# The masks of windowed attention scores as eight small products in place of two full ones

**Profiler page.** One profiled execution on the slowest core, in us unless ns is written; L12 is line 12 of the kernel. 1 busy time (PEld: TensorE's weight loads), 2 busy tenths in 40 slices (PEclk: granted clock), 3 DMA queues, 4 the chain that ended last, 5 costly groups with the idle time before them and its releaser, 6 DMA issues. The chain is left out here.

```text
span 1865.5 us, 77485 instructions
## 1 busy us (share of the span) xinstructions
PE 1705.1 (91%) x32320; PEld 1257.1 (67%) x32320; DVE 1585.5 (85%) x2633; ACT 1244.1 (67%) x1900; POOL 1322.4 (71%) x845
## 2 busy tenths in 40 slices
PE   2666678999999999999999999999999999999985
PEld 1555446767777777777777777777777777777764
DVE  3455588989999999999999999999999999999982
ACT  2564546667676777767677776767677676767763
POOL 2111177788787878878787887878788787878860
PEclk9698989999999999999999999999999999999996
DMA  4000012212122221222222121222222122221211
GB/s 130 1 1 1 1 35 68 67 46 71 43 68 71 58 59 49 65 65 58 64 58 59 53 78 49 58 64 52 68 56 70 50 58 66 62 53 37 65 41 47
DMA packets 90279, 101.08 MB, mean 54 GB/s; under 512 B 33394, under 2 KB 48368, under 8 KB 89968
## 3 DMA queue, kind: packets, MB, share of 16 engines
q1 hardware_dynamic: 90224, 100.29, 20.5%
HBM read 20.54 MB, written 1.05 MB: 12 GB/s over the span
## 5 line engine op out<-in xcount | busy, mean ns | idle before, releaser
L928 POOL TENSOR_TENSOR rnorm<-ssm,minus_half 128x16 f32<-128x16 f32 x192 | 601.5, 3140 | 8.1 <-DVE ssm L1220 8.1
L1430 PE MATMUL slot<-wqkv,xsT 128*128 (+1 forms) x1152 | 573.3, 608 | 22.3 <-DVE x L1278 15.9
L921 POOL TENSOR_TENSOR qk<-qk,qk_sin 128x1024 f32<-128x1024 f32 x192 | 453.2, 2361 | 127.0 <-DVE qk_sin L1203 127.0
L1430 PEld LDWEIGHTS slot<-wqkv,xsT 128*128 128x128 f32 x1152 | 194.8, 192 | 139.5 <-issue 103.5
L1229 DVE TENSOR_TENSOR qk<-qk,rnorm 128x1024 f32<-128x1024 f32 x192 | 236.9, 1234 | 35.6 <-POOL qk L921 21.8
L1195 DVE TENSOR_TENSOR qk<-slot,rot_l 128x1024 f32<-128x1024 f32 x192 | 234.0, 1219 | 23.0 <-PE slot L1430 11.3
L1203 DVE TENSOR_TENSOR qk_sin<-slot,rot_l 128x1024 f32<-128x1024 f32 x192 | 233.1, 1214 | 0.0
L1213 DVE TENSOR_REDUCE ss<-squares 128x16 f32<-128x1024 f32 x192 | 227.9, 1187 | 0.0
L1486 PEld LDWEIGHTS slot<-PT,Vw 64*64 64x64 f32 x9216 | 191.3, 136 | 48.8 <-issue 48.8
L1498 PEld LDWEIGHTS slot<-wo,oT 128*128 128x128 f32 x1536 | 188.0, 193 | 46.9 <-issue 39.1
L1081 ACT ACTIVATE PT<-slot 128x1024 f32<-128x1024 f32 x96 | 98.1, 1022 | 175.5 <-PE slot L1466 175.5
(11 more groups left out here) (140 smaller groups left out, 3236.8 us busy)
## 6 DMA issues: line engine op xcount, KB each, us to landing
Vw<-V SPq DMA_DIRECT2D x384, 128.0 KB, 2.3
Vw<-V SPq DMA_DIRECT2D x384, 64.0 KB, 2.0
wqkv<-in_L_ffn_Wqkv SPq DMA_DIRECT2D x30, 256.0 KB
wo<-in_L_ffn_Wo SPq DMA_DIRECT2D x24, 128.0 KB
xs<-x SPq DMA_DIRECT2D x48, 56.0 KB
qk<-in_L_attn_x SPq DMA_DIRECT2D x4, 512.0 KB, 4.3
w<-in_L_ffn_W SPq DMA_DIRECT2D x6, 341.0 KB, 3.0
wqkv<-in_L_ffn_Wqkv SPq DMA_DIRECT2D x1, 1536.0 KB
```

Source lines behind the costliest of these rows:

```text
L921: pool.tensor_tensor(out=qk[:, b, which, :], in0=qk[:, b, which, :], in1=qk_sin[:, which, :], op=ALU.add).then_inc((uq_done, uk_done)[whic ...
L928: pool.tensor_tensor(out=rnorm[:, b, h], in0=ssm[:, b, h], in1=minus_half[:, h], op=ALU.pow).then_inc((rq_done, rk_done)[which], 1)
L1430: mm = pe.matmul(at[:, BANK * h:BANK * h + BANK], xsT[:, b * P:(b + 1) * P], w, start=True, stop=True)
```

**Timings so far.**

| | before |
|---|---|
| time, median of 3 runs | 1867.25 us (1863.71 to 1871.95) |
| profiled execution: its time, its span | 1867.34 us, 1865.5 us |
| TensorE products busy | 1705.1 us, 91% |
| TensorE weight loads busy | 1257.1 us, 67% |
| VectorE busy | 1585.5 us, 85% |
| ScalarE busy | 1244.1 us, 67% |
| GpSimd busy | 1322.4 us, 71% |

**Reference program.**

```python
def local_attention(q, k, v):                  # w = 32
    bq, bk, bv = (t.reshape(b, h, nw, w, d) for t in (q, k, v))
    bk2, bv2 = (look(bk), look(bv))            # previous window and own: 64 keys
    mask = (it < jb) | (it > jb + w) | (jb == -1)
    sim = jnp.einsum('bhwie,bhwje->bhwij', bq, bk2) * QK_SCALE
    sim = jnp.where(mask, -jnp.finfo(sim.dtype).max, sim)
    attn = jax.nn.softmax(sim, -1)
    return jnp.einsum('bhwij,bhwje->bhwie', attn, bv2)
```

**Patch.** The two mask products of a stage, each with the identity of 128 by 128, become eight, each with 64 rows by 32 columns of the identity: one for each window `w` and bank `e`, in the array tiles that the scores use. Each still streams 512 columns. The part that depends on the pair's number is kept to the first window of tile `b` = 0; its mask is copied by ScalarE once a pair into a fixed tile, `edge_band`. Since the identity's rows now start at `HD * e`, the special mask is also laid out in rows 64 to 95. A semaphore increment on TensorE's queue stands ahead of the products.

```diff
-    first = inside & ((j >= WIN) | (np.arange(P)[:, None] >= WIN))
+    first = inside & ((j >= WIN) | (np.arange(P)[:, None] % HD >= WIN))
...
+        edge_band = sb("edge_band", [P, KEYS], BF16)
...
+        scores_go = sem("scores_go")
...
                 def k_edge(p, b):
 
                     after(act, kT_ready, 2 * p + b)
+                    if b == 0:
+                        act.activation(edge_band[:, :].unsqueeze(1), band[:, bass.ds(p % BP, 1), :], ACT.Copy)
                     act.activation(kT[:, b, :, 0:WIN], kT[:, 1 - b, :, P:P + WIN], ACT.Copy,
                                    scale=keep[:, bass.ds(p % BP, 1)] if b == 0 else 1.0).then_inc(edge_ready, 1)
...
                     pe.wait_ge((kT_ready, qbd_ready)[b], 2 * p + b + 1)
-                    m = band[:, bass.ds(p % BP, 1), :] if b == 0 else band[:, BP - 1:BP, :]
-                    for e in range(2):
-                        pe.matmul(at[:, BANK * e:BANK * e + BANK].rearrange("p (h k) -> p h k", h=HP), ident_b[:, :],
-                                  m.to_broadcast([P, HP, KEYS]), start=True, stop=False, skip_group_check=True)
+                    pe.sem_inc(scores_go)
+                    for w in range(NW):
+                        for e in range(2):
+                            rws = slice(HD * e, HD * e + HD)
+                            src = HD * e + WIN * (w % 2)
+                            m = edge_band[rws, :].unsqueeze(1) if b == 0 and w == 0 else band[rws, BP - 1:BP, :]
+                            pe.matmul(at[WIN * w:WIN * w + WIN, BANK * e:BANK * e + BANK].rearrange("p (h k) -> p h k", h=HP),
+                                      ident_b[rws, src:src + WIN], m.to_broadcast([HD, HP, KEYS]),
+                                      start=True, stop=False, skip_group_check=True)
```

**Effect.** Faster: a run takes 0.73% less time than it did.

The changed kernel takes 1855.14 us, the median of 5 runs (1850.35 to 1858.33), against 1867.25 us: 12.1 us less, a ratio of 0.9927 with a 95% interval of 0.9900 to 0.9955. The profiled execution took 1850.91 us, with a span of 1849.1 us; it was among the two fastest of the five.

The account below looks back on a forecast made before the run. It took TensorE to set the pace, with VectorE close behind: 0.26 us saved in each of 96 stages is 25 us, of which four fifths, 20 us, give 1847 us; 1834 to 1861 us in eight cases of ten.

Parts of the forecast that it names:

- the eight products overlap: Mask products ahead of the scores: all eight small ones were estimated at 0.28 us, against 0.54 us for two full ones.
- a stage becomes shorter by about 0.26 us: TensorE's stage of scores: small masks remove about 0.26 us in each of 96 stages, 25 us.
- an allowance for imperfect overlap: Mask products: 0.22 us for one stream, raised to 0.28 us for eight, with starts 0.0116 us apart and imperfect overlap.
- the eight might stream in turn: Mask products of a stage: the eight run one after another, 1.76 us at 0.22 us each; no chance given here.
- nothing need be charged for ScalarE's copy and the semaphore: Additions: the once-a-pair copy, smaller than the 0.52 us edge copy, costs nothing on an engine with idle time; semaphore hidden.
- four fifths of the saving come off: Whole kernel: of 25 us taken from TensorE's queue, four fifths, 20 us, come off the time.
- VectorE close behind: Loop: VectorE, busy 187.19 of 200 us against TensorE's 197.89, was the reason to take only four fifths.
- all 48 pairs gain alike: Whole run: the same saving of about 0.26 us was counted in both stages of all 48 pairs, 96 stages.

**Why the prediction held, and which step of it was mis-sized.**

The kernel works on pairs of token tiles, 48 of them, with one stage of scores for each of a pair's two tiles; the 40 of them that all take the same time are called settled here. The main cause of the measured gain is that TensorE's stage of scores of the first tile of a pair became 0.33 us shorter, on the path that sets the pair. With its masks alone made small, the settled pair fell from 32.64 to 32.30 us, and with both tiles' to 32.26 us; with the second tile's alone it was 32.60 us, and the time stayed at 1868.08 us against 1868.90.

- **That the eight products overlap, and that a stage becomes shorter by about 0.26 us: right, and a little too small.** From the first mask product to the first score it was 0.54 us and is 0.22, where the forecast had 0.28, with an allowance for imperfect overlap that was not needed; the stage as a whole lost 0.33 us. That the eight might stream in turn, 1.76 us at 0.22 us each, did not come about: together they took 0.41 us, one takes 0.386.
- **That nothing need be charged for ScalarE's copy and the semaphore: right.** The kernel with the first tile's masks alone has the copy and one of the semaphores, and gained the 0.34 us that its stage became shorter.
- **That four fifths of the saving come off, with VectorE close behind: here the sum was mis-sized.** The saving was 0.67 us a settled pair and 0.38 arrived, 57%. This error and the one on the stage's size nearly cancel, which is luck: twice 0.26 us at four fifths is 0.42 us a pair. The next limit was not VectorE's work but a chain on GpSimd, the sums of q and k, a table, the powers of the norms. It runs beside the second tile's stage and took 15.43 us before and 15.44 us after, up to VectorE's product of k with its norms, on which TensorE's transpose of k waits. I charged one share to both stages, where one stage was worth all of its gain and the other almost none. The busy shares could not tell: in 200 us of the loop before the change GpSimd was busy 82% and TensorE 99%. What could have told is the list of waits, where that product of VectorE's had waited for GpSimd by 0.3 us a pair already before.
- **That GpSimd's chain is what held the second tile's gain back** was tested by moving one product of 0.72 us out of it, to a place where GpSimd is idle. With the change the pair then fell to 32.06 us and the time to 1843.95 us; without the change the same move gave 32.64 us and 1868.14 us.
- **That all 48 pairs gain alike: not quite.** In the profiled executions the 40 settled pairs give 15.6 of the 16.4 us by which the span became shorter. What lies ahead of them took 7.1 us longer than before the change, 6.1 of it in the six pairs before the settled ones, and the end 8.0 us less. The two almost cancel there. By the median the gain is 12.1 us, and the forecast was 20. How much of that difference the first pairs and the end make in the other timed executions stays open; the five spread over 8 us, and the mean granted clock goes with them, from 0.976 in the fastest (1850.35 us) to 0.959 in the slowest (1858.33 us).

**What to carry to other kernels.**

Before a saving is multiplied by the number of its places, ask of each place which chain ends last behind it. The same saving of a third of a microsecond was worth everything in one stage of the pair and almost nothing in the other, because an engine that is idle a fifth of the time had its unbroken stretch just there. A wait of a few tenths in front of an instruction that feeds the busy engine, here 0.3 us a pair before the change, is the sign to look for, and moving a piece of work out of that stretch is worth trying together with the saving, not alone.

Products that prepare the ground for small products are worth trying in the same tiles of the array as those: here eight of them took 0.41 us together where one takes 0.386, and the work behind them started 0.32 us sooner.

**What the runs showed of the hardware that was not expected.**

The loop's first pairs are written out as straight code, and there TensorE stood idle for "issue", with no wait that the profile knows: 14.3 us in 230 to 440 us after the change, 6.4 us before (sums over TensorE's products in the lists of waits). With the first tile's masks alone small it was 11.6 us, with the second tile's alone 8.2; with GpSimd's table product moved it was 15.0 us with the change and 5.4 without. The timeline after shows what follows such a gap:

```profile
362.42 1.33 PE L1466 MATMUL slot<-kT,qT 64*32 64x64 f32 x112
365.66 0.35 PE L1466 MATMUL slot<-kT,qT 64*32 64x64 f32 x16 [1.91 <-issue]
...
366.50 4.50 PE L1522 MATMUL slot<-xnT,w 128*114 128x256 f32 x12
```

The twelve products at 366.50 take 4.50 us where a settled pair needs about 2.75, and the granted clock of 365 to 370 us is 0.66 where it is 1.00 later; TensorE had been busy only 2.27 of the 5 us before. Within that stretch it is 0.50 from 367 to 369 us, and 1.00 again from 370 to 371. From the first pairs' copies, the six pairs ahead of the settled ones took 207.7 us with both stages changed and 208.9 us with the table moved as well, against 200.5 to 202.9 us in the other four kernels. The idle time rises with the number of added instructions (6.4 us with none, 8.2 and 11.6 with one tile's, 14.3 with both tiles'), from which I estimate that they are what TensorE waited for there, but each figure is of one execution and no run took them away from those pairs alone.

At the end it went the other way. The busy rows of the 20 us that end 30 us before the end, after the change (span; PE, PEld, DVE, ACT, POOL; clock; DMA):

```profile
1799.10:1819.10 20.00, 15.55 (x452) 14.00 (x451) 6.48 (x16) 10.91 (x18) 3.02 (x7) 0.91 0.03 6
```

The granted clock is 0.91, and in the stretch of before at the same distance from its end it was 0.57, with TensorE busy about as long (16.05 us). It was 0.66 with the first tile's masks alone small and 0.83 with the second tile's alone; with GpSimd's table product moved it was 0.91 with the change and 0.57 without. What tips the clock there was not tried.
